# An adaLN transformer block with a routed FFN: the gate folded into v, one operation for the residual sum, and an earlier start of GpSimd's weight subtractions

## What was changed

The gate is multiplied onto v as v leaves PSUM; the bias of v, cut in three bf16 parts by GpSimd, enters PSUM by a matmul. What is left of the residual sum is one operation. The first guess of the second layer norm's Newton step lies in PSUM. On GpSimd the first weight subtraction precedes the layer norm of batches 3 and 4, the others follow it. The transposes of the third batch's x move behind the first batch's values; v is taken ahead of the logits; the first tile's sum and product stand ahead of the last positions; the parts of the later tiles' table are made at iterations 2, 3, 4 and 6.

```diff
+        rs2 = psum[:, 3, T - 2 * NB:T].rearrange("p (a n) -> p a n", a=2)
-        TABLE_AT = (0, 1, 2, 4)
+        TABLE_AT = (2, 3, 4, 6)
...
-            refine1(2, B, 3)
-            normalise1(2)
-            normalise1(3)
...
+            weights_lo(0)
+            refine1(2, B, 3)
+            normalise1(2)
+            normalise1(3)
+            for n in range(1, 2 * NCH):
+                weights_lo(n)
             for b in range(2):
                 row_to(b)
-            for n in range(2 * NCH):
-                weights_lo(n)
             send(0)
...
             qk_round(0, 1)
+            weights_hi(0)
             ht_take(1)
             guess1(2, B, 3)
-            weights_hi(0)
+            weights_hi(1)
...
-                vec.tensor_tensor(v[:, b % 2], psum[:, 3].rearrange("p (j d) -> p j d", j=J),
-                                  bv_bc[:].unsqueeze(1).to_broadcast([P, J, P]), ALU.add).then_inc(v_ready, 1)
+                vec.tensor_tensor(v[:, b % 2], psum[:, v_in(b)].rearrange("p (j d) -> p j d", j=J),
+                                  over_j(ga, b), ALU.mult).then_inc(v_ready, 1)
...
+                if b == 0:
+                    v_take(0)
+                if b + 1 < B:
+                    v_take(b + 1)
                 if 2 <= b < B + 2:
                     logits_take(b - 2)
-                if b + 1 < B:
-                    v_take(b + 1)
...
-                    vec.scalar_tensor_tensor(out=att[:], in0=psum[:, 7].rearrange("p (j d) -> p j d", j=J),
-                                             scalar=rinv[:, 0:1], in1=over_j(ga, b), op0=ALU.mult, op1=ALU.mult) \
-                        .then_inc(att_ready, 1)
-                    dve.wait_ge(att_ready, b + 1)
-                    vec.tensor_tensor(x[:, b], att[:], x[:, b], ALU.add).then_inc(x1_ready, 1)
+                    mine = x[:, b]
+                    vec.scalar_tensor_tensor(out=mine, in0=psum[:, 7].rearrange("p (j d) -> p j d", j=J),
+                                             scalar=rinv[:, 0:1], in1=mine, op0=ALU.mult, op1=ALU.add) \
+                        .then_inc(x1_ready, 1)
...
                 if b == B + 1:
+                    expert.load(0)
                     xt_rest(0)
                     xt_rest(1)
+                    first_sum(0)
+                    expert.load(1)
+                    first_product(0)
...
+                mm(acc, ones_bf[0:3, :], bv_parts[:].unsqueeze(1).to_broadcast([3, J, P]), start=True, stop=False,
+                   skip_group_check=True)
...
-                if b == 0:
-
-                    turn_x(2)
...
                 if b < B:
                     values(b)
+                if b == 0:
+                    turn_x(2)
```

More of the change, by code:

```diff
@@ L90, in adaln_block @@
         bqk = sb("bqk", [P, 2])
-        bv_bc = sb("bv_bc", [P, P])
+        bv3 = sb("bv3", [3, P])
+        bv_cut = sb("bv_cut", [3, P])
+        bv_parts = sb("bv_parts", [3, P], BF16)
+        past = sb("past", [P, 2])
         gate_w = sb("gate_w", [P, E])
@@ L114, in adaln_block @@
         ln_v = sb("ln_v", [P, 2, NB])
-        rs0 = sb("rs0", [P, 2, NB])
+        rs0 = sb("rs0", [P, NB])
         newton_a = sb("newton_a", [P, 2, NB])
@@ L130, in adaln_block @@
         rinv = sb("rinv", [P, 1])
-        att = sb("att", [P, J, P])
         rows = sb("rows", [P, 2, J, K2, RW])
@@ L212, in adaln_block @@
         mod_ready = sem("mod_ready")
-        gates_loaded = sem("gates_loaded")
+        ga_loaded = sem("ga_loaded")
+        gb_loaded = sem("gb_loaded")
+        bv_loaded = sem("bv_loaded")
+        bv_ready = sem("bv_ready")
         w_hi_ready = sem("w_hi_ready")
@@ L236, in adaln_block @@
         rinv_ready = sem("rinv_ready")
-        att_ready = sem("att_ready")
         x1_ready = sem("x1_ready")
@@ L240, in adaln_block @@
         rs2_ready = sem("rs2_ready")
+        newton2_step = sem("newton2_step")
+        shift_ready = sem("shift_ready")
         norm2_ready = sem("norm2_ready")
@@ L301, in turned2_in, with v_in @@
             return (7, 7, 1, 2)[b]
+        def v_in(b):
+            return 7 if b == 0 else 3
         def weights(n):
@@ L331, in _ @@
                     sp.dma_start(bqk[:, n:n + 1], col(w)).then_inc(small_loaded, 16)
-            sp.dma_start(bv_bc[:], row(bv_in).to_broadcast([P, D])).then_inc(small_loaded, 16)
+            sp.dma_start(bv3[:], row(bv_in).to_broadcast([3, D])).then_inc(bv_loaded, 16)
             sp.dma_start(gate_w[:], gate_w_in).then_inc(small_loaded, 16)
@@ L343, in _ @@
             sp.wait_ge(gates_stored, 16)
-            for n, g in enumerate((ga, gb)):
-                sp.dma_start(g[:], gate_rows[:, n].unsqueeze(0).to_broadcast([P, B, D])).then_inc(gates_loaded, 16)
+            sp.dma_start(ga[:], gate_rows[:, 0].unsqueeze(0).to_broadcast([P, B, D])).then_inc(ga_loaded, 16)
+            sp.dma_start(gb[:], gate_rows[:, 1].unsqueeze(0).to_broadcast([P, B, D])).then_inc(gb_loaded, 16)
             w3_v = w3_in.rearrange("e (c p) d -> p c e d", c=FC)
@@ L447, in _ @@
             nc.gpsimd.memset(pad[:, AT_TO:AT_TO + 1].bitcast(I32), 1 << 20).then_inc(pad_ready, 1)
+            for n in range(2):
+                done(nc.gpsimd.tensor_scalar(past[:, n:n + 1], part_f[:], float(n + 1), None, ALU.is_ge))
+            pool.wait_ge(bv_loaded, 16)
+            for n in range(2):
+                done(nc.gpsimd.tensor_copy(bv_parts[:], bv3[:]))
+                done(nc.gpsimd.tensor_scalar(bv_cut[:], bv_parts[:], past[0:3, n:n + 1], None, ALU.mult))
+                done(nc.gpsimd.tensor_tensor(bv3[:], bv3[:], bv_cut[:], ALU.subtract))
+            nc.gpsimd.tensor_copy(bv_parts[:], bv3[:]).then_inc(bv_ready, 1)
             def weights_lo(n):
@@ L464, in refine1 @@
                 rows = slice(first * J, last * J)
-                mv1, guess = mv[:, 0, rows], rs0[:, 0, rows]
+                mv1, guess = mv[:, 0, rows], rs0[:, rows]
                 even, odd = newton_a[:, 0, rows], newton_b[:, 0, rows]
@@ L572, in rsqrt_guess @@
                 act.wait_ge(act_step, lns[0])
-                ac(rs0[:, layer, blocks], ln_v[:, layer, blocks], ACT.Exp, scale=-0.5).then_inc(done, 1)
+                ac(rs2[:, 0, blocks] if layer else rs0[:, blocks], ln_v[:, layer, blocks], ACT.Exp, scale=-0.5) \
+                    .then_inc(done, 1)
             def ht_take(b):
@@ L588, in qk_round @@
                 if b == 0 and n == 0:
-                    act.wait_ge(small_loaded, 80)
+                    act.wait_ge(small_loaded, 64)
                 ac(qk[:, n], psum[:, 1 + n], ACT.Identity, bias=bqk[:, n:n + 1]).then_inc(qk_ready, 1)
@@ L609, in normalise2 @@
             def normalise2(b):
-                act.wait_ge(norm2_ready, b + 1)
+                act.wait_ge(norm2_ready, 2 * b + 2)
                 if b >= 2:
@@ L670, in _ @@
                     ht_take(b + 2)
-                for n in ((1, 2, 3), (4,), (7,), (), (), ())[b]:
+                for n in ((2, 3), (4,), (7,), (), (), ())[b]:
                     weights_hi(n)
@@ L746, in variances, with refine1 @@
                 ins.then_inc(done_sem, 1)
-            def refine_begin(layer, b, rs_ready):
+            def refine1(b):
                 rows = slice(b * J, b * J + J)
-                guess, even, odd = rs0[:, layer, rows], newton_a[:, layer, rows], newton_b[:, layer, rows]
-                dve.wait_ge(rs_ready, b + 1)
-                done(vec.scalar_tensor_tensor(out=even, in0=mv[:, layer, rows, 1], scalar=EPS, in1=guess,
+                guess, even, odd = rs0[:, rows], newton_a[:, 0, rows], newton_b[:, 0, rows]
+                dve.wait_ge(rs1_ready, b + 1)
+                done(vec.scalar_tensor_tensor(out=even, in0=mv[:, 0, rows, 1], scalar=EPS, in1=guess,
@@ L754, in refine_begin @@
                                               op0=ALU.add, op1=ALU.mult))
                 done(vec.scalar_tensor_tensor(out=odd, in0=even, scalar=-0.5, in1=guess, op0=ALU.mult, op1=ALU.mult))
-            def refine_end(layer, b):
-                rows = slice(b * J, b * J + J)
[L759 to L763, removed]
+                done(vec.scalar_tensor_tensor(out=rstd[:, 0, rows], in0=odd, scalar=1.5, in1=guess,
+                                              op0=ALU.add, op1=ALU.mult))
@@ new lines, in refine1, with refine2_begin @@
+                done(vec.scalar_tensor_tensor(out=nmr[:, 0, rows], in0=mv[:, 0, rows, 0], scalar=-1.0,
+                                              in1=rstd[:, 0, rows], op0=ALU.mult, op1=ALU.mult))
+            def refine2_begin(b):
+                rows = slice(b * J, b * J + J)
+                guess, shift = rs2[:, 0, rows], rs2[:, 1, rows]
+                even, odd = newton_a[:, 1, rows], newton_b[:, 1, rows]
+                dve.wait_ge(rs2_ready, b + 1)
+                vec.scalar_tensor_tensor(out=even, in0=mv[:, 1, rows, 1], scalar=EPS, in1=guess,
+                                         op0=ALU.add, op1=ALU.mult).then_inc(newton2_step, 1)
```

(90 more changed lines are left out.)

## The computation

```python
mod = (silu(c) @ wmod).reshape(4, 6, 1, -1)
sa, ca, ga, sb, cb, gb = (mod[:, i] for i in range(6))
ga, gb = (sign(g) * max(abs(g), 0.25) for g in (ga, gb))
h = layernorm(x) * (1 + ca) + sa
q, k, v = h @ Wq + bq, h @ Wk + bk, h @ Wv + bv
s = where(causal, q @ k.T / sqrt(128), -1e30)
e = exp(s - max(s, both axes)); w = e / sum(e, both axes)
x = x + ga * (w @ v)
h = layernorm(x) * (1 + cb) + sb
top2 = top_k(h @ gate_w + gate_b, 2); p = softmax(top2)
y_e = silu(((h@w1+b1) * (h@w2+b2)) @ wg + bg) @ w3 + b3     # for each expert
x = x + gb * sum(p * y_e over the two chosen)
```

## The kernel as it stood

| | |
|---|---|
| time, median of 3 (lowest to highest) | 205.2 us (205.09 to 205.9) |
| profiled execution, its time | 205.72 us |
| profiled execution, its span | 203.9 us |
| TensorE busy | 159.9 us (78%) |
| VectorE busy | 146.7 us (72%) |
| ScalarE busy | 118.6 us (58%) |
| GpSimd busy | 108.8 us (53%) |
| chain that ended last, by engine | PE 63%, DVE 18%, DMA 6%, issue 5%, POOL 4% |

### One profiled run, no edit

The page is one execution under the profiler, slowest core; times in us unless marked ns, Lnnn a source line. Parts: engine busy times, 40 slices in busy tenths (PEclk is TensorE's granted clock), DMA queues, the critical chain, the costliest instruction groups (busy, mean ns, idle before and its releaser), DMA issues.

```text
span 203.9 us, 4449 instructions
## 1 busy us (share of the span) xinstructions
PE 159.9 (78%) x1017; PEld 134.4 (66%) x1017; DVE 146.7 (72%) x474; ACT 118.6 (58%) x304; POOL 108.8 (53%) x152
## 2 busy tenths in 40 slices
PE   0799950798865955559999999999999999997400
PEld 0555720685845934337889999999998999996300
DVE  2686399438685888468787877888878877883494
ACT  5246900586825332232688888888887888886300
POOL 7005995065937776776745544445554554445410
PEclk9999997579997575555999999999999999999955
DMA  5894755994001111344313122212211372040045
GB/s 167 203 344 137 213 169 169 359 347 103 0 3 52 54 52 52 71 114 107 115 57 81 52 63 55 70 42 65 54 52 50 86 208 61 30 131 17 6 138 171
DMA packets 30521, 22.02 MB, mean 108 GB/s; under 512 B 3207, under 2 KB 29327, under 8 KB 30496
## 3 DMA queue, kind: packets, MB, share of 16 engines
q1 hardware_dynamic: 26640, 16.72, 29.7%
q0 software_dynamic: 2272, 4.24, 6.4%
q10 hardware_dynamic: 1584, 0.79, 1.3%
HBM read 15.85 MB, written 6.34 MB: 109 GB/s over the span
## 4 chain that ended last, share of the span: by engine, by line
PE 63%; DVE 18%; DMA 6%; issue 5%; POOL 4%; SPq 1%; ACT 1%; DVEq 1%; POOLq 0%
PE psum L1275 8%; DVE x L939 5%; PE psum L1039 5%; PE psum L1264 5%; PE psum L1041 5%; PE psum L1040 5%; PE psum L1266 4%; PE psum L1265 4%; PE psum L1245 4%; PE psum L1254 4%; PE psum L1117 4%; POOL xs_rows L514 3%; PE psum L1074 2%; PE psum L1066 2%; PE psum L1172 2%
## 5 line engine op out<-in xcount | busy, mean ns | idle before, releaser
L530 POOL DMA_INDIRECT y_rows<-y,xg x39 | 45.4, 1165 | 46.4 <-ACT y L695 45.6
L514 POOL DMA_INDIRECT xs_rows<-rows,pos_i x32 | 31.6, 987 | 14.4 <-issue 9.0
L1004 DVE TENSOR_TENSOR h2t<-psum,rec 128x512 f32<-128x512 f32 x39 | 27.0, 692 | 15.6 <-PE psum L1041 14.9
L456 POOL TENSOR_TENSOR rec<-raw,rec 128x256 fp32r<-128x256 f32 x32 | 22.5, 748 | 11.3 <-ACT rec L603 11.3
L1264 PE MATMUL psum<-rec,zt_hi 128*128 x78 | 25.7, 329 | 0.9 <-ACT psum L689 0.9
L1275 PE MATMUL psum<-rec,st 128*128 x156 | 23.9, 275 | 0.9 <-DVE y L1024 0.9
L1265 PE MATMUL psum<-rec,zt_lo 128*128 x78 | 22.1, 283 | 0.0
L1039 PE MATMUL psum<-rec,xt 128*128 x39 | 19.7, 505 | 3.0 <-DVE h2t L1004 3.0
L1266 PE MATMUL psum<-rec,zt_hi 128*128 x78 | 22.0, 282 | 0.0
L1275 PEld LDWEIGHTS psum<-rec,st 128*128 128x128 f32 x156 | 20.6, 190 | 1.3 <-issue 1.3
L718 ACT ACTIVATE ht<-psum 128x256 f32<-128x256 f32 x39 | 15.0, 385 | 10.4 <-PE psum L1266 10.1
(11 more groups left out here) (178 smaller groups left out, 374.9 us busy)
## 6 DMA issues: line engine op xcount, KB each, us to landing
xg<-xs_rows SPq DMA_DIRECT2D x39, 65.0 KB, 1.9
raw<-in_L_ffn_w_dram SPq DMA_DIRECT2D x8, 256.0 KB, 4.6
raw<-in_L_ffn_wg_dram SPq DMA_DIRECT2D x4, 512.0 KB
rec<-in_L_ffn_b_dram SPq DMA_DIRECT2D x2, 1024.0 KB, 7.7
raw<-y_rows SPq DMA_DIRECT2D x3, 512.0 KB, 4.5
x<-in_L_attn_x_dram SPq DMA_DIRECT2D x4, 256.0 KB, 4.7
rec<-in_L_ffn_w_dram SPq DMA_DIRECT2D x2, 512.0 KB, 6.8
rec<-in_L_ffn_bg_dram SPq DMA_DIRECT2D x1, 1024.0 KB, 11.3
```

Source lines behind the costliest of these rows:

```text
L456: ins = nc.gpsimd.tensor_tensor(lo[:, e, half], full[:, e, half], hi[:, e, half].bitcast(F32), ALU.subtract)
L514: nc.gpsimd.indirect_dma_start(xs_rows, bass.IndirectOffsetOnAxis(pos_i[:, n:n + 1].bitcast(U32), axis=0), rows[:, b % 2, j, k], None).the ...
L530: nc.gpsimd.indirect_dma_start(y_rows, bass.IndirectOffsetOnAxis(xg[:, t % XR, AT_TO:AT_TO + 1].bitcast(U32), axis=0), y[:, t % YR], None, ...
L1004: vec.tensor_tensor(x12[:], psum[:, UP], b12, ALU.add).then_inc(m_x12, 1)
```

## A guess before measuring

The prediction took one VectorE operation, the first batch's attention sum with x, to bound the kernel where the change acts. It summed 205.2 - 9.1 - 1.8 + 1.7 to about 196 us, range 192.5 to 199.5.

## On the chip

The kernel now needs 3.0% less time.

The kernel after takes 199.04 us (median of 4, 198.2 to 200.76); the kernel before took 205.4 us beside it. The ratio is 0.9699 with a 95% interval of 0.9624 to 0.9773: 3.0% faster, and the interval lies clear of 1. The profiled execution took 198.2 us with a span of 196.5 us, 7.4 us less than the 203.9 us of before.

A forecast was written before the change was run, and what follows sets the result against it.

The forecast's parts named there:

- GpSimd holds the sum: First batch's attention sum with x, in SBUF alone: lasts 9.10 us, until GpSimd's sixteen weight subtractions are over.
- this is one stall, of one operation: First batch's sum: the only stall, on the chain of waits; later attention sums, with less GpSimd work beside them, cost far less.
- the sum is done 9.1 us earlier, near 25.1 us: First batch's sum with x: done at about 25.1 us, not 34.2, so 9.1 us gained.
- 1.5 to 2 us more are gained on the way to the first dispatch: Later batches each lose a 0.69 to 1.3 us operation, v leaves the way, about 0.7 us goes back: 1.5 to 2 more.
- the pair becomes one operation: Scaling by the gate and sum with x: replaced by one operation with a PSUM operand, in the form that took 0.75 us.
- The first dispatch near 49.5 us: First dispatch to the experts: comes near 49.5 us, against 59.59 before.
- the end of GpSimd's subtractions at 47 to 48: GpSimd's weight subtractions: about 23 us of work starting near 15, over by 47 to 48 us, just in time.
- The later table, 1.5 to 2 us given back: Later tiles' table: finished in iteration 6 instead of 4, two tiles of 2.4 us later; 1.5 to 2 us given back.

## Looking back

### Why the prediction was right, and where a term of it was off

The main cause of the outcome: in the kernel before, VectorE's sum of the first batch's attention with x, with both operands in SBUF, stood 9.10 us behind GpSimd's unbroken run of sixteen weight subtractions, and everything up to the first dispatch (GpSimd's first transfer of rows to the experts) stood behind the sum. The change gives the sum, and the Newton step behind it, an operand in PSUM; the sum then takes 0.75 us in the midst of such a run, and the first dispatch comes 10.5 us earlier. The lead grows to 12.7 us at the ninth tile, and 5.0 of that are lost again, because the table that gives each later tile its expert and its first row is made two iterations later and TensorE stands for the tenth tile's rows. That leaves 205.4 to 199.04 us.

- That GpSimd holds the sum: right. With the kernel before changed only so that GpSimd begins after the first sum, this sum took 0.69 us as it stood. The Trainium skill, SBUF — State Buffer, section "Who interferes with whom", says that a VectorE instruction with two SBUF inputs contends with a GpSimd instruction that reads SBUF, and one with at most one SBUF input, outside the modes that use two ports, does not. The traces agree: with an operand in PSUM 0.69 to 0.76 us inside a run, with both in SBUF up to 9.19. The Trainium skill, the same page, section "Summary: rules for kernel authors", also has the second of two such instructions wait until the first finishes. One subtraction takes 0.73 us. Some operations waited just for the one that was running, but the held sum waited for a dozen, and there the measurement decides.
- That this is one stall, of one operation, because the later sums have less of GpSimd's work beside them: wrong as a picture. With the kernel before changed only so that the scaled product stays in PSUM, the sum took 0.69 us, but the first operation of the Newton step, four numbers in each partition, was held for 5.46 us in its place, and the kernel took 201.05 us. The change moves the Newton step's guess to PSUM as well, which the prediction counted for nothing; in the kernel without it the first dispatch came only 4.8 us earlier. And in the kernel before itself the second batch's sum also fell into a run, of eight subtractions, yet got in after 1.28 us, so the work beside it does not tell which sum is held:

```profile
42.58 5.99 POOL L456 TENSOR_TENSOR rec<-raw,rec 128x256 fp32r<-128x256 f32 x8 [8.94 <-ACT rec L603]
...
45.33 1.28 DVE L939 TENSOR_TENSOR x<-att,x 128x512 f32<-128x512 f32 x1
```

- That the sum is done 9.1 us earlier, near 25.1 us, and that 1.5 to 2 us more are gained on the way to the first dispatch: the total was near, the parts less so. The sum is done at 26.19 us, 8.0 us earlier, as the first batch's maximum, ahead of it on the path, already starts 1.17 us later than before (18.33 against 17.16). Behind it 2.5 us are gained, and 2.4 of them by the second batch's statistics, which follow the first batch's by 10.06 us instead of 12.42. That the two misses nearly cancel is luck. What the folded gate, the bias matmul and the moved transposes give, each by itself, was not run.
- That the pair becomes one operation: not what counts. The kernel after with its sum in two operations through SBUF took 200.26 us, as its sums happened not to be held. With GpSimd's old order instead, and the operands in PSUM, it took 199.32 us, and neither the sums nor the Newton step were held; with both the old order and the sum in SBUF the traced execution held the sum for 9.19 us again and took 210.3 us. So the operands in PSUM are what makes the gain sure. With GpSimd's new order and the sum in SBUF the first sum fell into a pause, and nothing in that kernel makes sure that it does.
- The first dispatch near 49.5 us and the end of GpSimd's subtractions at 47 to 48: right, 49.11 and 47.4. But the 49.5 does not follow from the prediction's own terms, which give 59.59 - 9.1 - 1.8 = 48.7.
- The later table, 1.5 to 2 us given back: the mechanism was right, the term too small. It measured 4.7 us: the kernel after took 199.04 us, and with the table at the old iterations 194.36 (4.0 us between the two traces). The wait itself was 2.69 us. What was left out is what a standstill of TensorE costs behind it: its granted clock fell to 0.50, a tile's first product took 0.78 us in place of 0.48, and the tile with the wait and the next one together lost 4.8 us against 2.4 us a tile. In the chain that ended last, too, the table, the load and then slow products follow one another.
- What the forecast counted without that term, 205.2 - 9.1 - 1.8 = 194.3 us, is close to what the kernel with the early table took (194.36), with the luck in its two parts. So the point forecast of 196.0 missed 199.04 by the size of one term, and the range of 192.5 to 199.5 held the time, though near its upper end.

### What to carry to other kernels

An operation that takes ten times its usual length in a trace has met something: look at what the other engine ran from its start to its end. Freeing one operation is not enough if the next on the path has the same weakness; walk down the path as far as the other engine's run lasts, and free all of them. And when a change moves the whole path forward, look for whatever was barely in time before: here a table moved the other way at the same time took back 4.7 us of some 11, in the wait and in the lower clock behind it.

### What the runs showed of the hardware

- A VectorE operation with both inputs in SBUF was held beside GpSimd's subtractions in two ways. In four traces it stood until the whole run was over: 9.10, 9.19, 6.96 and 5.46 us, each ending 0.02 to 0.55 us after the run's last subtraction. The size of the held operation did not decide it: 512 numbers in each partition and 4 were held alike.
- Elsewhere it stood only until the subtraction that was running ended. In the kernel before with GpSimd's late begin, the four Newton operations took 0.27, 0.65, 0.44 and 0.65 us, each ending 0.02 us after a subtraction, inside the same run that later held the sum for 6.96; without a run beside them they take 0.14 to 0.16. In the kernel before, the second batch's sum took 1.28 us; the subtraction behind it then took 1.18 us instead of 0.73. In the kernel after with the sum in SBUF, the second sum was not held at all, 0.69 us, and one subtraction took 1.20 us. What decides between these cases the runs do not show; in one kernel it may be what parts 201.6 from 210.3 us.
- The kernel after is not free of it. On the way to its first dispatch three small operations of the routing with all tensors in SBUF (lines 831, 834 and 840) take 0.71, 0.62 and 0.48 us inside GpSimd's last run, and 0.23, 0.26 and 0.16 for the next batch, when the run is over. That is 1.2 us; what it costs the kernel was not run.
- A wait of 2.69 us of TensorE was followed by products at 0.78 us in place of 0.48 for about a tile (granted clock 0.50 from 98.9 to 102.3 us, 1.00 before and after), and the wait with what followed cost 4.7 us of the kernel's time.
